# 98 columns of edges in place of 100 in a graph-network kernel

### What is the reference?

```python
# x [50000, 256]; src, dst [12500] (src uniform, dst denser at low ids, both sorted by dst)
def gat(x, src, dst, W, att_src, att_dst, bias):          # 8 heads of 32
    h = einsum('nf,fhd->nhd', x, W)
    e = leaky_relu(sum(h * att_src)[src] + sum(h * att_dst)[dst], 0.2)
    e_exp = exp(e - segment_max(e, dst)[dst])
    alpha = e_exp / (segment_sum(e_exp, dst)[dst] + 1e-16)
    return relu(segment_sum(h[src] * alpha, dst) + bias)

def edge_layers(x, src, dst, thetas, phis, gammas, betas): # 3 layers
    for l in range(3):
        xi, xj = x[src], x[dst]
        e = relu((xj - xi) @ thetas[l].T + xi @ phis[l].T)
        agg = segment_max(e, src, num_segments=50000)      # empty segments become 0
        x = relu((agg - mean(agg, 0)) * rsqrt(var(agg, 0) + 1e-5) * gammas[l] + betas[l])
    return x

x1  = layernorm(x + gat(x, src, dst, ...))
out = layernorm(x1 + edge_layers(x1, src, dst, ...))
```

### What does the change do?

The number of places is rounded up to a whole number of columns in place of a whole number of tiles: 98 columns, 12,544 places. There are still 25 tiles, and the last has two columns, 256 edges, in every pass: its gathers and scatters, transposes, products, copies, scans and stores take only these. The softmax over all edges lies on 128 partitions of 784 in place of 800 elements. The counts that semaphores are waited on follow. The diff, cut to one example of each kind:

```diff
-EP = NS * SUP
-NC = EP // P
+NC = -(-E // P)
+EP = NC * P
...
+        def cols(t):
+            return min(G, NC - t * G)
+        def width(t):
+            return cols(t) * P
+        def edges(t):
+            return slice(t * SUP, t * SUP + width(t))
+        def cols_landed(t, ring):
+            return sum(cols(u) for u in range(t % ring, t + 1, ring))
...
# attention pass: gathers, transposes, products, score
-                    for g in range(G):
+                    for g in range(cols(t)):
                         pl.indirect_dma_start(rows_in[:, par, a, g, :], None, x[:, :],
...
-                        pe.wait_ge((s_src_got, s_dst_got)[a][t % 2], 64 * (t // 2 + 1))
+                        pe.wait_ge((s_src_got, s_dst_got)[a][t % 2], 16 * cols_landed(t, 2))
...
-                        m = pe.matmul(bank[5 + j], w_sb[:, k, j * P:(j + 1) * P], turned[:, par, 0, k, :], start=(k == 0), stop=(k == 1))
+                        m = pe.matmul(bank[5 + j][:, 0:width(t)], w_sb[:, k, j * P:(j + 1) * P], turned[:, par, 0, k, 0:width(t)], start=(k == 0), stop=(k == 1))
...
# message pass
-                    v.tensor_tensor_scan(num[:, par, j, :], same_b[:, b, :], al_ps[par][:, j, :],
+                    v.tensor_tensor_scan(num[:, par, j, 0:width(t)], same_b[:, b, 0:width(t)], al_ps[par][:, j, 0:width(t)],
                                          num[:, 1 - par, j, SUP - 1:SUP] if t else 0.0, ALU.mult, ALU.add).then_inc(s_num, 1)
...
-                for g in range(G):
+                for g in range(cols(t)):
                     pl.indirect_dma_start(x1_dram[:, :], bass.IndirectOffsetOnAxis(ap=idx[:, D_END, t * G + g:t * G + g + 1], axis=0),
...
# edge layers: gathers, products, scan, stores
-                for g in range(G):
+                for g in range(cols(t)):
                     pl.indirect_dma_start(conv_in[:, b, 1, g, :], None, agg_dram[l - 1][:, :],
...
-                        m = pe.matmul(far_bank[j], thp[:, l, 0, k, j * P:(j + 1) * P], far_t[:, par, k, :], start=(k == 0), stop=(k == 1))
+                        m = pe.matmul(far_bank[j][:, 0:width(t)], thp[:, l, 0, k, j * P:(j + 1) * P], far_t[:, par, k, 0:width(t)], start=(k == 0), stop=(k == 1))
...
-                for b in range(2):
+                for b in range(row_banks(t)):
...
-                    v.tensor_tensor_scan(runmax[:, par, j, :], mask[:, tl % 2, :], far_bank[j], initial, ALU.add, ALU.max).then_inc(s_conv_scan, 1)
+                    v.tensor_tensor_scan(runmax[:, par, j, 0:width(t)], mask[:, tl % 2, 0:width(t)], far_bank[j][:, 0:width(t)], initial, ALU.add, ALU.max).then_inc(s_conv_scan, 1)
...
# final pass
-                    m = pe.matmul(bank[4 + par], mean_w[:, :], fin_t[:, t % FT, k, :], start=(k == 0), stop=(k == 1))
+                    m = pe.matmul(bank[4 + par][:, 0:width(t)], mean_w[:, :], fin_t[:, t % FT, k, 0:width(t)], start=(k == 0), stop=(k == 1))
...
-                for g in range(G):
+                for g in range(cols(t)):
                     pl.indirect_dma_start(x1_dram[:, :], bass.IndirectOffsetOnAxis(ap=idx[:, S_END, t * G + g:t * G + g + 1], axis=0),
```

More of the change, by code:

```diff
@@ L899, in gat_score @@
                 v.wait_ge(s_score_stored[par], 16 * (t // 2))
-            v.tensor_copy(score[:, par, :], bank[4][0:H, :]).then_inc(s_score, 1)
+            v.tensor_copy(score[:, par, 0:width(t)], bank[4][0:H, 0:width(t)]).then_inc(s_score, 1)
         def xd_store(sp, t):
-            sp.wait_ge(s_dst_got[t % 2], 64 * (t // 2 + 1))
-            sp.dma_start(xd_dram[t * SUP:(t + 1) * SUP, :].rearrange("(g p) f -> p g f", p=P), rows_in[:, t % 2, 1, :, :]).then_inc(s_xd_stored[t % 2], 16)
+            sp.wait_ge(s_dst_got[t % 2], 16 * cols_landed(t, 2))
+            sp.dma_start(xd_dram[edges(t), :].rearrange("(g p) f -> p g f", p=P), rows_in[:, t % 2, 1, 0:cols(t), :]).then_inc(s_xd_stored[t % 2], 16)
         def score_store(sp, t):
             sp.wait_ge(s_score, t + 1)
-            sp.dma_start(score_dram[:, t * SUP:(t + 1) * SUP], score[:, t % 2, :]).then_inc(s_score_stored[t % 2], 16)
+            sp.dma_start(score_dram[:, edges(t)], score[:, t % 2, 0:width(t)]).then_inc(s_score_stored[t % 2], 16)
         def soft_flags_dve(v):
@@ L1055, in rows @@
                     v.wait_ge(s_x1_squares, G * (t - 3))
-                for n in range(G):
+                for n in range(cols(t)):
                     v.scalar_tensor_tensor(x1_big[:, t, n, :], bank[n // 2][:, (n % 2) * D:(n % 2 + 1) * D], 0.0, xd[:, t % MR, n, :],
                                            ALU.max, ALU.add, accum_out=sum1[:, q, n:n + 1]).then_inc(s_x1_sum, 1)
-                v.wait_ge(s_x1_sum, G * (t + 1))
+                v.wait_ge(s_x1_sum, min(G * (t + 1), NC))
                 v.tensor_scalar(mean1[:, q, :], sum1[:, q, :], -1.0 / (D * ROOT), None, ALU.mult).then_inc(s_x1_mean, 1)
@@ L1114, in stds @@
                     a.wait_ge(s_x1_newton, 4 * (k - 1))
-                for n in range(G):
+                for n in range(cols(t)):
                     a.activation(sq1[:, n, :], x1_big[:, t, n, :], ACT.Square, scale=1.0 / ROOT, bias=mean1[:, q, n:n + 1],
                                  accum_out=var1[:, q, n:n + 1]).then_inc(s_x1_squares, 1)
-                a.wait_ge(s_x1_squares, G * (t + 1))
+                a.wait_ge(s_x1_squares, min(G * (t + 1), NC))
                 if t % 2 or t == NS - 1:
@@ L1163, in half @@
         def half(j, t):
-            return h_big[:, t, j, :]
+            return h_big[:, t, j, 0:width(t)]
         def turns_before(l, t):
@@ L1172, in tiles_before, with far_landed, row_banks, banks_before @@
             return l * (NS // 2 + 1 - par) + t // 2
-        def ring_before(b, l, t):
-            return l * len(range(b, NS, RC)) + t // RC
+        def far_landed(l, t):
+            return l * sum(cols(u) for u in range(t % RC, NS, RC)) + cols_landed(t, RC)
+        def row_banks(t):
+            return -(-cols(t) // 2)
+        def banks_before(l, t):
+            return l * sum(row_banks(u) for u in range(NS)) + 2 * t
         def conv_sync(sp, l):
@@ L1185, in masks @@
                 for m, flat in ((mask, neg_dram), (mask_n, end_dram)):
-                    sp.dma_start(m[:, tl % 2, :], flat[t % NS * SUP:(t % NS + 1) * SUP].partition_broadcast(P)).then_inc(s_conv_mask[tl % 2], 16)
+                    sp.dma_start(m[:, tl % 2, 0:width(t % NS)], flat[edges(t % NS)].partition_broadcast(P)).then_inc(s_conv_mask[tl % 2], 16)
             def store(t):
-                sp.wait_ge(s_agg_kept, 2 * (l * NS + t) + 2)
-                sp.dma_start(agg_dram[l][t * SUP:(t + 1) * SUP, :].rearrange("(g p) f -> p g f", p=P), agg_rows[:, t % 2, :, :]).then_inc(s_agg_stored[t % 2], 16)
+                sp.wait_ge(s_agg_kept, banks_before(l, t) + row_banks(t))
+                sp.dma_start(agg_dram[l][edges(t), :].rearrange("(g p) f -> p g f", p=P), agg_rows[:, t % 2, 0:cols(t), :]).then_inc(s_agg_stored[t % 2], 16)
             first = 2 if l else 0
@@ L1227, in later_pool @@
                         if t == SLOTS_EARLY + k * SLOTS_STEPS:
-                            pl.wait_ge(s_slot_late[k], 16 * G * SLOTS_STEPS)
-                    for c in range(3 * t + min(t, 2), min(3 * t + min(t, 1) + 4, G * (NS - SLOTS_EARLY))):
+                            pl.wait_ge(s_slot_late[k], 16 * min(G * SLOTS_STEPS, NC - G * (SLOTS_EARLY + k * SLOTS_STEPS)))
+                    for c in range(3 * t + min(t, 2), min(3 * t + min(t, 1) + 4, NC - G * SLOTS_EARLY)):
                         slot_lookup(pl, SLOTS_EARLY * G + c, s_slot_late[c // (G * SLOTS_STEPS)])
                 pl.wait_ge(s_conv_turned, turns_before(l, max(t - RC + 1, 0)))
-                for g in range(G):
+                for g in range(cols(t)):
                     pl.indirect_dma_start(conv_in[:, b, 1, g, :], None, agg_dram[l - 1][:, :],
@@ L1238, in conv_pe @@
                 pe.wait_ge(s_phi, L)
-                pe.wait_ge(s_x1_sum, G * NS)
+                pe.wait_ge(s_x1_sum, NC)
             def turn(t):
                 b = t % RC
-                pe.wait_ge(s_far_got[b], 64 * (ring_before(b, l, t) + 1))
+                pe.wait_ge(s_far_got[b], 16 * far_landed(l, t))
                 for n in range(4 if l == 0 else 2):
@@ L1246, in turn @@
                     if n == 2:
-                        pe.wait_ge(s_near_got[b], 64 * (t // RC + 1))
+                        pe.wait_ge(s_near_got[b], 16 * cols_landed(t, RC))
                     use = turns_before(l, t) + n
@@ L1309, in keep @@
                         kept = (far_t, near_t)[n // 2]
-                        a.activation(kept[:, par, n % 2, :], turn_bank[n % 2], ACT.Copy).then_inc(s_conv_kept, 1)
+                        a.activation(kept[:, par, n % 2, 0:width(t)], turn_bank[n % 2][:, 0:width(t)], ACT.Copy).then_inc(s_conv_kept, 1)
                         if n == 2:
                             b = t % RC
-                            a.wait_ge(s_near_got[b], 64 * (t // RC + 1))
```

(21 more changed lines are left out.)

26 lines of the change are left out of this document (13 added, 13 removed).

### What did one profiled run look like?

How to read it: one execution, slowest core, us unless ns; L and a number is a source line. 1 busy time by engine, 2 the same in 40 slices (tenths; PEclk the granted TensorE clock), 3 DMA queues, 4 the chain that set the end, 5 groups by cost and what they waited for, 6 DMA issues and landing times.

```text
span 1806.2 us, 16717 instructions
## 1 busy us (share of the span) xinstructions
PE 1096.2 (61%) x3863; PEld 564.6 (31%) x3863; DVE 1252.3 (69%) x2661; ACT 994.6 (55%) x2638; POOL 973.9 (54%) x1033
## 2 busy tenths in 40 slices
PE   0148988870016651999997699897999987000000
PEld 0023333320003331555553355453544444000000
DVE  8847777669979990455553355463666678988898
ACT  4736877764455773344443455553555453766665
POOL 1057776677767777777772777613545137630000
PEclk9999999985558785999999799998999999555555
DMA  8276899987684673688885466855866359999999
GB/s 366 106 224 228 284 347 358 365 264 240 215 308 144 221 237 104 210 265 259 262 261 148 94 181 184 173 155 127 152 137 138 87 183 307 422 402 371 365 393 370
DMA packets 177390, 436.11 MB, mean 241 GB/s; under 512 B 28804, under 2 KB 108810, under 8 KB 157324
## 3 DMA queue, kind: packets, MB, share of 16 engines
q1 hardware_dynamic: 109020, 229.52, 36.4%
q0 software_dynamic: 44800, 100.49, 21.5%
q10 hardware_dynamic: 23472, 105.03, 15.9%
HBM read 257.16 MB, written 182.32 MB: 243 GB/s over the span
## 4 chain that ended last, share of the span: by engine, by line
PE 32%; DVE 21%; DMA 21%; POOL 11%; issue 7%; ACT 6%; SPq 1%; ACTq 1%; DVEq 0%; POOLq 0%
PE ps L1262 10%; PE ps L1275 10%; DMA out<-arena 10%; DMA arena<-x 6%; POOL arena L1233 4%; PE ps L1252 3%; POOL arena L1214 3%; ACT arena L825 3%; DVE stat L786 3%; POOL slot L680 2%; PE ps L1439 2%; DVE arena L783 2%; DVE arena L1048 2%; PE ps L867 2%; DVE big L1057 2%
## 5 line engine op out<-in xcount | busy, mean ns | idle before, releaser
L1347 DVE TENSOR_TENSOR_SCAN arena<-arena,ps 128x512 f32<-128x512 f32 x150 | 191.1, 1277 | 260.2 <-PE ps L1262 235.5
L840 POOL DMA_INDIRECT arena<-x,idx x200 | 189.7, 948 | 171.4 <-DVE idx L604 91.0
L1233 POOL DMA_INDIRECT arena<-agg,slot x200 | 189.0, 945 | 171.8 <-PE ps L1252 74.1
L1262 PE MATMUL ps<-arena 128*128 128x512 f32 x600 | 277.2, 606 | 5.9 <-DVE arena L1347 5.9
L1275 PE MATMUL ps<-arena 128*128 128x512 f32 x600 | 274.1, 600 | 8.9 <-ACT arena L1317 8.9
L1214 POOL DMA_INDIRECT arena<-x,idx x200 | 189.2, 946 | 62.0 <-issue 58.8
L1544 ACT ACTIVATE ps<-arena 128x256 f32<-128x256 f32 x391 | 143.5, 367 | 102.5 <-DVE arena L1516 102.5
L825 ACT ACTIVATE arena<-arena,shift,inv 128x256 f32<-128x256 f32 (+1 forms) x311 | 156.1, 587 | 52.2 <-DVE shift L817 35.5
L1351 DVE TENSOR_TENSOR ps<-arena,ps 128x512 f32<-128x512 f32 x150 | 103.9, 695 | 105.8 <-PE ps L1275 105.8
L1317 ACT ACTIVATE arena<-big,bn_shift,bn_scale 128x512 f32<-128x512 f32 x100 | 75.9, 806 | 164.6 <-PE ps L1275 154.4
L1275 PEld LDWEIGHTS ps<-arena 128*128 128x128 f32 x600 | 115.5, 193 | 154.5 <-issue 145.1
(11 more groups left out here) (214 smaller groups left out, 2148.6 us busy)
## 6 DMA issues: line engine op xcount, KB each, us to landing
arena<-x SPq DMA_DIRECT2D x39, 1280.0 KB, 10.1
out<-arena SPq DMA_DIRECT2D x39, 1280.0 KB, 12.5
arena<-x ACTq DMA_DIRECT2D x31, 1280.0 KB, 10.7
x<-arena ACTq DMA_DIRECT2D x31, 1280.0 KB, 6.5
agg<-arena SPq DMA_DIRECT2D x50, 512.0 KB, 4.0
arena<-not_same SPq DMA_DIRECT2D x75, 256.0 KB
arena<-last_of SPq DMA_DIRECT2D x75, 256.0 KB
x_dst<-arena SPq DMA_DIRECT2D x25, 512.0 KB, 3.7
```

Source lines behind the costliest of these rows:

```text
L840: pl.indirect_dma_start(rows_in[:, par, a, g, :], None, x[:, :], bass.IndirectOffsetOnAxis(ap=idx[:, k, t * G + g:t * G + g + 1], axis=0)) ...
L1233: pl.indirect_dma_start(conv_in[:, b, 1, g, :], None, agg_dram[l - 1][:, :], bass.IndirectOffsetOnAxis(ap=slot[:, t * G + g:t * G + g + 1] ...
L1262: m = pe.matmul(far_bank[j], thp[:, l, 0, k, j * P:(j + 1) * P], far_t[:, par, k, :], start=(k == 0), stop=(k == 1))
L1347: v.tensor_tensor_scan(runmax[:, par, j, :], mask[:, tl % 2, :], far_bank[j], initial, ALU.add, ALU.max).then_inc(s_conv_scan, 1)
```

### How fast was the old version?

| what | value |
|---|---|
| time, median of 3 runs (lowest, highest) | 1820.01 us (1818.45, 1820.69) |
| the profiled execution's own time | 1807.97 us |
| its span | 1806.2 us |
| busy: PE, DVE, ACT, POOL | 1096.2, 1252.3, 994.6, 973.9 us |
| chain that ended last: PE, DVE, DMA, POOL, issue | 32%, 21%, 21%, 11%, 7% |
| the chain's costliest lines | L1262 10%, L1275 10% (far and near products of the edge layers) |
| granted TensorE clock, 900 to 1200 us and 1200 to 1420 us | 0.94 and 0.97 |

### What happened to the run time?

New time over old: 0.9868, so faster.

The changed kernel took 1790.71 us (median of 4 runs, 1787.59 to 1791.40) and the kernel before 1819.23 us (median of 4). The ratio is 0.9868, with a 95% interval of 0.9838 to 0.9898: 1.3% faster, about 24 us by the ratio. The medians themselves differ by 28.5 us, which is within that interval; one of the four runs of before was quick (1807.43 us). In a second comparison the same two kernels gave 0.9813 (0.9767 to 0.9859). The two profiled executions differ by less, 1806.2 against 1789.6 us of span, since the profiled execution of before was among that kernel's quick ones too (1807.97 us): over the 29 runs of the later comparisons, on two chips, it took 1801.26 to 1820.97 us.

What follows compares the result with a forecast made beforehand. Six passes run one after the other, each ending in a last tile and a drain the next waits for; 17 + 5.5 + 3 + 2 + 0.5 = 28 us, less 3 us absorbed, takes 1820 us to 1795 us, range 1784 to 1806 us.

Steps and rivals of the forecast that it cites:

- The edge layers: Three edge layers: half the last tile's TensorE period plus half its drain off each, together some 17 us.
- the period term: Edge layers: half of TensorE's fixed period per tile comes off, about 5.0, 4.3 and 3.9 us.
- the drain: Edge layers, work behind the last product: half comes off, the store's fixed part staying, 1 to 1.5 us per layer.
- The message pass: Message pass: two scatters fewer, 2.5 us, and the last tile's products, scans and squares, another 3 us.
- The sum: Whole kernel: 17 + 5.5 + 3 + 2 + 0.5, 28 us, less 3 us the row normalization absorbs.
- The attention pass: Attention pass: last products of 6.42 us fall to about half, 3 us; part can be lost to the row normalization.
- The softmax's forecast: Softmax over all edges: 2% shorter, under 1 us, entered in the sum as 0.5 us.
- The final pass: Final pass: its short last tile gives about 2 us.

Runs made afterwards that it cites:

- the kernel with all columns full: Program form of the half kernels (a column count for each pass), 100 columns in every pass, against the kernel before: 1815.02 us against 1813.21 us, ratio 1.000.

### Why was the prediction right?

The change saves time in two ways. The kernel is a row of passes, and in the three edge layers, where TensorE sets the pace and the next layer waits for the last tile, half of that tile's period comes off once in each: some 14 us. Ahead of the layers GpSimd's queue of indirect DMAs sets the pace, and eight DMAs fewer stand in it: some 10 us by their spacing, an estimate. The forecast was 25 us, to 1795 us; measured were 1790.71 us and a ratio of 0.9868 (about 24 us), and 0.9813 in a second comparison. The direction and the size hold, the size partly by luck. The three edge layers are the main part: with the short tile in the layers and the final pass alone the kernel had a ratio of 0.9899, 18 us of the whole, of which the traces place some 14 us at the layers' last tiles. With the short tile in the attention and message passes and the slot scatters alone it had 0.9934, 12 us. "Short" below means a last tile of two columns, "full" one of four.

**The edge layers, forecast 17 us, measured 17 us, of which some 3 us are not the tile's.** The step was half of a tile's period on TensorE, 5.0, 4.3 and 3.9 us, and 1 to 1.5 us of drain in each, the drain being the work between the last product and what the next pass waits for. Over four profiles with full and four with short layers the means are 275.8 against 270.9 us in the first layer, 258.9 against 251.0 in the second and 213.5 against 209.1 in the third: 4.9, 7.9 and 4.4 us. In the first and the third layer the four values on either side lie within 2.3 us and never overlap. So the period term was right (4.3 us in the first layer's chain, where 5.0 were forecast), and the drain was too large: about 0.5 us rather than 1 to 1.5 us. In the third layer the drain becomes VectorE's, because the last tile's first products (L1288) are done before VectorE has finished the tile ahead. The chain of the kernel after there (start us, us, what):

```profile
1428.50 3.44 PE ps L1288 x8
1431.94 3.45 PE ps L1301 x8
...
1435.48 0.70 DVE ps L1377
...
1436.69 0.71 DVE big L1380 x3
...
1437.42 1.39 DVE arena L1373 x2
```

L1377 and L1380 here still belong to the tile before the last; the last tile's scans (L1373) follow them without waiting for TensorE.

The second layer's 7.9 us look like more than the half tile. There VectorE also waits for loads of the mask "last_of". The waits of VectorE in the second layer (engine line, what it waited for, us in total, times, longest us), in the kernel before and in the kernel after:

```profile
DVE arena L1347 <- DMA arena<-last_of: 23.5, 4, 12.8
```

```profile
DVE arena L1373 <- DMA arena<-last_of: 25.2, 4, 12.4
```

These waits were 9.2 to 25.0 us in the four profiles with full layers and 10.9 to 25.2 us in the four with short ones. (In four of the eight one more wait of 3.8 to 5.9 us stands in the same place, for which the profile names no cause; with it the means are 21.1 and 19.7 us.) Cut in three, the layer shows what belongs to the last tile. From the statistics of the first layer to the first products of the seventeenth tile all eight took 171.6 to 172.9 us. From the first products of the last tile to the end it was 10.1 to 10.2 us with full and 6.3 to 6.4 us with short tiles, and one step earlier another 0.5 us came off: 4.3 us in all, the size of the other layers. Most of the rest, 3.3 us, lies in between, where VectorE waits for the masks; the stretch from the seventeenth tile to the last took 72.4 to 79.5 and 69.7 to 76.4 us, and 76.4 and 73.2 us in the changed kernel's two profiles. As far as eight profiles tell, this part is chance between executions. The layers' sum is then some 14 us rather than 17.

**The message pass, forecast 5.5 us, measured 2.6 us: this step was wrong.** It took 2.5 us for two scatters less and another 3 us for the last tile's products, scans and squares. The second part is off the path. GpSimd does the slot scatters and 44 slot lookups ahead of this pass and comes to its first scatter late, at 569.6 us in the kernel before and at 579.4 us in the kernel with all columns full, while VectorE has worked on the message pass since 541 us. From there it goes from scatter to scatter at 1.29 us. The scatters of the message pass in the kernel before (durations in ns, first and last start; then what GpSimd sat idle for before them, us and times):

```profile
L1142 POOL DMA_INDIRECT x<-big,idx x100: 983/984/1017, 569.6 to 699.1; - x100
...
  issue: 28.1, 92
  ACT big L1128: 4.3, 8
```

and in the kernel with all columns full, in its form with a count for each pass:

```profile
L1164 POOL DMA_INDIRECT x<-big,idx x100: 983/985/1022, 579.4 to 707.2; - x100
...
  issue: 29.6, 97
  ACT big L1150: 0.9, 3
```

In the second, 97 of 100 scatters waited for nothing but GpSimd's own pace, and the other three no longer than the usual 0.30 us; the last tile's products could be free and the end would not move. In the first, GpSimd came 10 us earlier. The 4.3 us before eight scatters are mostly that 0.30 us again: only two waits were longer, 1.13 us at 663 us and 1.33 us at 675 us, neither of them at the last tile, whose rows ScalarE had finished at 691.2 us, 4 us before their first scatter at 695.2 us. So two scatters' worth is what this pass gives. With the message pass alone shortened the ratio was 1.0002 (0.9977 to 1.0026), which puts 5.5 us just outside the interval (0.9970); in its trace the stretch from the first scatter to the first gather of the layers was 127.6 us against 130.0 to 131.8 us with full tiles, two scatters' worth.

**A term was missing: the slot scatters.** GpSimd has 98 instead of 100 of them between its attention gathers and the early lookups, at a mean of 1.37 us before (369.6 to 505.1 us for 99 steps). A slot scatter writes the table in which the later layers look up their rows. As GpSimd holds back the message scatters, these count. The stretch from the last attention gather to the first message scatter fell from 201.6 us (mean of four) to 198.3 us (mean of four), 3.3 us. The sum had it nowhere, and it made up for the message term. The Trainium skill, page "DMA: Bandwidth & Descriptors", section "SWDGE vs HWDGE vs iDMA", says that for DMAs issued from GpSimd a GpSimd core runs software that computes the descriptors; the trace agrees in that each indirect DMA of 128 rows holds GpSimd for about 1 us (0.95 us on average for a gather, 0.98 us for a message scatter, 1.05 us for a slot scatter), whoever needs its data.

**The attention pass, forecast 3 us less 3 us absorbed.** The step was half of the pass's last products on TensorE. GpSimd doesn't wait for them: in the kernel before it goes from the last attention gather (368.4 us) straight to the slot scatters (369.6 us). What counts is again its queue, from which four gathers at 1.25 us are gone, 5.0 us by that spacing. This is an estimate: up to the last attention gather the eight profiles spread over 16 us (365.2 to 381.5 us), and the mean is only 2.7 us lower with the short tile. With the attention and message passes and the slot scatters alone shortened the kernel took 1804.52 us, a ratio of 0.9934, 8 to 16 us faster. Eight indirect DMAs fewer (four gathers at 1.25 us, two slot scatters at 1.37 us, two message scatters at 1.29 us) make 10.3 us, inside that interval; the differences of the traces' means (2.7, 3.3 and 2.6 us) add to 8.6 us. No run shortened the attention pass alone, so its 5 us are not shown by themselves. The softmax's forecast of 0.5 us was not looked at alone either; it runs beside the slot scatters, and GpSimd's queue is the longer way there.

**The final pass, forecast 2 us, measured none where it was looked for.** From the last statistics to the first group of the last stage it took 82.0 us with full and 82.5 us with short tiles. The last stage's first loads do not hang on the last tile. The chain of the kernel after there (start us, us, what):

```profile
1512.51 1.15 DVE big L1492
...
1513.67 0.36 SPq L1448
...
1514.07 0.48 SPq L1524
...
1516.91 14.39 DMA arena<-x
```

SyncE issues in the order of its program. L1448 is its last load of the final pass, which waits for the sum (L1492) of the tile four back; right behind it come the first loads of the last stage (L1524, L1525). The first, issued at 1514.9 us, lets VectorE begin at 1523.5 us; the row above is the third, which takes 14.39 us. VectorE's last sum of the final pass ends at 1518.6 us, while the first load is still under way.

**The last stage was not in the forecast, and differs.** It fell from 274.6 to 266.1 us between the first two profiles, half of their whole difference of 16.6 us. This is not a tidy gain. Its DMA engines are busy 0.99 of the time in both, at 388 and 401 GB/s, and over all profiles it took 272.8 to 279.0 us where the final pass was full and 266.1 to 273.8 us where it was short. Two scatters of the final pass fewer run beside it, which could account for some 2.5 us by their pace; that is argued and not shown. The rest of the 5.0 us between the means is within the spread of equal kernels (266.1 and 270.4 us for the same program). That the smaller scratch buffers lie better in device memory stays possible for this stage: the two profiles with small buffers have 266.1 and 270.4 us, the six with the old sizes 270.1 to 279.0 us. In the whole time it doesn't show: with the buffers at their old size the changed kernel took 1780.76 us, no more than the 1786.74 us beside it, though with spreads of 14 and 18 us.

So the total came out right partly by luck, since errors met: 3 us too much in the layers' drain, 3 us in the message pass and 2 us in the final pass, against 3.3 us of slot scatters, some 5 us of attention gathers (the estimate above) and whatever the last stage really gives, none of which was in the sum.

### What carries over to other kernels?

In a row of passes with barriers between them, a half-empty last tile costs half a period and little drain in each pass whose pace the tile's own engine sets (here the three edge layers, 4.3 to 4.9 us each), and it is read from the profile as period times such passes. Before counting the drain of a pass, look at which engine comes late to it: if one engine's queue (here GpSimd's indirect DMAs) is still busy with an earlier job, what is taken out of that queue counts, wherever in it that stands, and the last tile's work on the other engines doesn't. And where an engine issues in order, ask which tile the next stage's first load really waits for; it may not be the last.

### What did the runs show of the hardware that was not expected?

The same program differed by up to 1% between executions (1801.26 to 1819.63 us over the 19 runs of before on one chip), with hardly any difference in granted clock (0.832 to 0.841 over all profiles). In the eight profiles the spread sits in stretches with much DMA: 16 us up to the last attention gather, 9 to 25 us of waits for 256 KB mask loads in the second layer, and 13 us in the last stage. The first layer, held by TensorE at a steady 10.1 us a tile, took 270.4 to 271.3 us with the short tile and 275.6 to 276.1 us with the full one. One profile of each kernel would have put half of the gain into the last stage.
